# Row statistics and gate maximum moved within the first attention; the experts' offset made in one GpSimd operation

### Which function is being tuned?

```python
x = x + jnp.tanh(g_xattn[0]) * _L0_xattn_ref(_layernorm(x), ctx_1024, ...)
x = x + jnp.tanh(g_ffn[0]) * _L0_ffn_ref(_layernorm(x), ...)
x = x + jnp.tanh(g_xattn[1]) * _L1_xattn_ref(_layernorm(x), ...)
x = x + jnp.tanh(g_ffn[1]) * _L1_ffn_ref(_layernorm(x), ...)

def _layernorm(x, axis=-1, eps=1e-05):
    m = jnp.mean(x, axis=axis, keepdims=True)
    v = jnp.var(x, axis=axis, keepdims=True)
    return (x - m) / jnp.sqrt(v + eps)

def _L0_ffn_ref(x, Wg, bg, We, be):
    probs = jax.nn.softmax(x @ Wg + bg, axis=-1)
    idx = jnp.argmax(probs, axis=-1)
    p = jnp.take_along_axis(probs, idx[..., None], axis=-1)[..., 0]
    e_idx = idx % We.shape[0]
    h = jax.nn.relu(jnp.einsum('bsd,edf->besf', x, We) + be[None, :, None, :])
    onehot = jax.nn.one_hot(e_idx, We.shape[0], dtype=x.dtype)
    return jnp.einsum('besf,bse->bsf', h, onehot) * p[..., None]
```

### What was edited?

In the first attention, the row sums come out of the VectorE operation that adds the attention to the rows, GpSimd makes minus the mean of them, and ScalarE sums the squares of the centred rows; `bn_stats` and `bn_aggr` go. ScalarE squares tiles 0 to 2 at the end of an iteration and tile 3 in the next one. The gate's maximum comes out of the operation that adds its bias, so `max` goes. For the experts, GpSimd makes the offset of a row in one operation from mean and scale instead of two. Cut to its core (lines with # name the place):

```diff
+FAR = 3.0e38
...
-        stats1, moments1 = mem.sbuf("stats1", [P, TILES, 6]), mem.sbuf("moments1", [P, TILES, 2])
+        row_sum1, square_sum1, spread1, minus_mean1 = [mem.sbuf(n, [P, TILES]) for n in (
+            "row_sum1", "square_sum1", "spread1", "minus_mean1")]
+        square1 = mem.sbuf("square1", [P, 2, D])
...
         # attend_and_route, scalar engine
+            def square_of(b, odd, i):
+                n = TILES * b + i
+                act.wait_ge(S["mean1_made"], n + 1)
+                wait_apart(act, S["squared1"], n - 1, passed)
+                act.activation(square1[:, i % 2], x1[:, odd, i, 0:D], ACT.Square, bias=minus_mean1[:, i:i + 1],
+                               accum_out=square_sum1[:, i:i + 1]).then_inc(S["squared1"], 1)
...
                 if route:
                     routed_hi(r, 1)
+                    square_of(p, 1 - odd, 3)
...
                 if route:
                     gate_mass(p, 3)
+                if attend:
+                    square_of(b, odd, 0)
+                    square_of(b, odd, 1)
                 if attend and not prefetch:
-                    for e in HI[:3]:
-                        expert_hi(e)
+                    expert_hi(HI[0])
+                    expert_hi(HI[1])
+                if attend:
+                    square_of(b, odd, 2)
+                if attend and not prefetch:
+                    expert_hi(HI[2])
...
         # attend_and_route, vector engine
             def gate_logits(uses, b, i):
                 n, bank = uses["gate", i]
-                dve.wait_ge(S["sum_ready"], n + 1)
-
                 wait(dve, S["massed"], TILES * b + max(i - 1, 0))
-                dve.tensor_tensor(logits[:, i % 2, :], sums[:, bank, :], bg_row[:], ALU.add
-                                  ).then_inc(S["sum_done"], 1)
+                wait_apart(dve, S["sum_ready"], n + 1, passed)
+                dve.tensor_tensor_reduce(logits[:, i % 2, :], sums[:, bank, :], bg_row[:], 1.0, -FAR, ALU.add, ALU.max,
+                                         accum_out=best[:, i:i + 1]).then_inc(S["sum_done"], 1)
                 return n + 1
 
             def gate_best(b, i, logits_at):
-                n = TILES * b + i + 1
                 wait_apart(dve, S["sum_done"], logits_at, passed)
-                dve.max(best[:, i, :], logits[:, i % 2, :]).then_inc(S["best_made"], 1)
-                dve.wait_ge(S["best_made"], n)
-                dve.tensor_scalar(minus_best[:, i:i + 1], best[:, i, 0:1], -1.0, None, ALU.mult
+                dve.tensor_scalar(minus_best[:, i:i + 1], best[:, i:i + 1], -1.0, None, ALU.mult
                                   ).then_inc(S["best_turned"], 1)
-                dve.max_index(best_at[:, i, :], best[:, i, :], logits[:, i % 2, :]).then_inc(S["best_found"], 1)
+                dve.max_index(best_at[:, i, :], best[:, i:i + 1].broadcast_to([P, 8]), logits[:, i % 2, :]
+                              ).then_inc(S["best_found"], 1)
...
             # add_up
+                if i == 0:
+                    wait_apart(dve, S["xn1_ready"], TILES * b, passed)
                 dve.scalar_tensor_tensor(x1[:, odd, i, 0:D], sums[:, bank, :], consts["gates"][:, 0:1], x[odd][:, i, :],
-                                         ALU.mult, ALU.add).then_inc(S["sum_done"], 1)
-                if i == 0:
-                    wait(dve, S["xn1_ready"], TILES * b)
-                dve.wait_ge(S["sum_done"], n + 1)
-                dve.bn_stats(stats1[:, i, :], x1[:, odd, i, 0:D]).then_inc(S["stats1_made"], 1)
-                wait_apart(dve, S["stats1_made"], TILES * b + i + 1, passed)
-                dve.bn_aggr(moments1[:, i, :], stats1[:, i, :]).then_inc(S["moments1_made"], 1)
+                                         ALU.mult, ALU.add, accum_out=row_sum1[:, i:i + 1]).then_inc(S["sum_done"], 1)
...
         # attend_and_route, GpSimd
+            def mean_routed(uses, b, i):
+                wait_apart(pool, S["sum_done"], uses["back", i][0] + 1, passed)
+                pool.tensor_scalar(minus_mean1[:, i:i + 1], row_sum1[:, i:i + 1], -1.0 / D, None, ALU.mult
+                                   ).then_inc(S["mean1_made"], 1)
+
             def normalize_routed(b, odd, i):
                 n = TILES * b + i + 1
-                wait_apart(pool, S["moments1_made"], n, passed)
-                pool.tensor_scalar(spread1[:, i:i + 1], moments1[:, i, 1:2], EPS, None, ALU.add).then_inc(S["spread1_made"], 1)
-                pool.tensor_scalar(minus_mean1[:, i:i + 1], moments1[:, i, 0:1], -1.0, None, ALU.mult).then_inc(S["mean1_turned"], 1)
+                wait_apart(pool, S["squared1"], n, passed)
+                pool.tensor_scalar(spread1[:, i:i + 1], square_sum1[:, i:i + 1], 1.0 / D, EPS, ALU.mult, ALU.add
+                                   ).then_inc(S["spread1_made"], 1)
...
                 if attend:
+                    mean_routed(s, b, 0)
                     for i in range(TILES):
+                        if i + 1 < TILES:
+                            mean_routed(s, b, i + 1)
                         normalize_routed(b, odd, i)
...
         # run_experts, GpSimd
-                pool.tensor_scalar(minus_mean[:], moments[:, 0:1], -1.0, None, ALU.mult).then_inc(mean_turned, 1)
                 pool.wait_ge(spread_made, n + 1)
                 pool.tensor_tensor(x[k][:, D:D + 1], spread[:], half[:], ALU.pow).then_inc(istd_made, 1)
-                pool.wait_ge(mean_turned, n + 1)
-                pool.wait_ge(istd_made, n + 1)
-                pool.tensor_tensor(x[k][:, D + 1:D + 2], minus_mean[:], x[k][:, D:D + 1], ALU.mult).then_inc(offset_made, 1)
+                wait_apart(pool, istd_made, n + 1, passed)
+                pool.tensor_scalar(x[k][:, D + 1:D + 2], moments[:, 0:1], x[k][:, D:D + 1], -1.0, ALU.mult, ALU.mult
+                                   ).then_inc(offset_made, 1)
```

More of the change, by code:

```diff
@@ L627, in attend_and_route @@
         x1 = mem.sbuf("x1", [P, 2, TILES, ROW])
-        stats1, moments1 = mem.sbuf("stats1", [P, TILES, 6]), mem.sbuf("moments1", [P, TILES, 2])
-        spread1, minus_mean1 = mem.sbuf("spread1", [P, TILES]), mem.sbuf("minus_mean1", [P, TILES])
+        row_sum1, square_sum1, spread1, minus_mean1 = [mem.sbuf(n, [P, TILES]) for n in (
+            "row_sum1", "square_sum1", "spread1", "minus_mean1")]
+        square1 = mem.sbuf("square1", [P, 2, D])
         xn1 = mem.sbuf("xn1", [P, TILES, D])
@@ L632, in attend_and_route @@
         logits = mem.sbuf("logits", [P, 2, D])
-        best, minus_best = mem.sbuf("best", [P, TILES, 8]), mem.sbuf("minus_best", [P, TILES])
+        best, minus_best = mem.sbuf("best", [P, TILES]), mem.sbuf("minus_best", [P, TILES])
         best_at = mem.sbuf("best_at", [P, TILES, 8], U32)
@@ L652, in attend_and_route @@
             "k_loaded0", "k_loaded1", "v_loaded", "filled", "scales_kept", "sum_ready", "sum_done", "turn_ready", "turn_done", "x_hi", "q_hi", "scored", "shifted", "weighed", "inverted", "v_ready", "out_hi",
-            "stats1_made", "moments1_made", "spread1_made", "mean1_turned", "istd1_made", "offset1_made",
-            "xn1_ready", "x1_hi", "best_made", "best_turned", "best_found", "massed", "expert_read",
+            "mean1_made", "squared1", "spread1_made", "istd1_made", "offset1_made",
+            "xn1_ready", "x1_hi", "best_turned", "best_found", "massed", "expert_read",
             "expert_made", "one_hot_made", "chance_made", "token_kept", "rank_picked", "rank_summed", "placed",
@@ L1300, in add_bias @@
                                        ).then_inc(S["x_biased"], 1)
+            def mean_routed(uses, b, i):
+                wait_apart(pool, S["sum_done"], uses["back", i][0] + 1, passed)
+                pool.tensor_scalar(minus_mean1[:, i:i + 1], row_sum1[:, i:i + 1], -1.0 / D, None, ALU.mult
+                                   ).then_inc(S["mean1_made"], 1)
             def normalize_routed(b, odd, i):
                 n = TILES * b + i + 1
-                wait_apart(pool, S["moments1_made"], n, passed)
-                pool.tensor_scalar(spread1[:, i:i + 1], moments1[:, i, 1:2], EPS, None, ALU.add).then_inc(S["spread1_made"], 1)
-                pool.tensor_scalar(minus_mean1[:, i:i + 1], moments1[:, i, 0:1], -1.0, None, ALU.mult).then_inc(S["mean1_turned"], 1)
+                wait_apart(pool, S["squared1"], n, passed)
+                pool.tensor_scalar(spread1[:, i:i + 1], square_sum1[:, i:i + 1], 1.0 / D, EPS, ALU.mult, ALU.add
+                                   ).then_inc(S["spread1_made"], 1)
                 pool.wait_ge(S["spread1_made"], n)
                 pool.tensor_tensor(x1[:, odd, i, D:D + 1], spread1[:, i:i + 1], half[:, 0:1], ALU.pow).then_inc(S["istd1_made"], 1)
-                pool.wait_ge(S["mean1_turned"], n)
                 pool.wait_ge(S["istd1_made"], n)
@@ L1364, in run_experts @@
         stats, moments = mem.sbuf("stats", [P, 6]), mem.sbuf("moments", [P, 2])
```

(6 more changed lines are left out.)

### What does the profiler show before the change?

One profiled execution on the slowest core, in us unless ns is written; L12 is line 12 of the kernel. 1 busy time (PEld: TensorE's weight loads), 2 busy tenths in 40 slices (PEclk: granted clock), 3 DMA queues, 4 the chain that ended last, 5 costly groups with the idle time before them and its releaser, 6 DMA issues. The chain is left out here.

```text
span 1570.5 us, 26284 instructions
## 1 busy us (share of the span) xinstructions
PE 1427.4 (91%) x7479; PEld 1047.1 (67%) x7490; DVE 1178.6 (75%) x2230; ACT 727.9 (46%) x1583; POOL 685.5 (44%) x1134
## 2 busy tenths in 40 slices
PE   7999978988999999999899998649999974999598
PEld 6888855666676776777677675437777753676365
DVE  5587635878888788888887886658777761899698
ACT  3321124534455544545344455335555532677554
POOL 0023342255234554333453332726666663454486
PEclk9999979999999999999999998869999997999799
DMA  6889750111112122101122103457787856664055
GB/s 208 241 283 319 246 187 9 44 67 73 39 42 72 66 72 72 66 19 66 66 72 72 45 34 135 154 176 219 233 229 227 233 169 212 202 211 115 31 204 202
DMA packets 105732, 213.40 MB, mean 136 GB/s; under 512 B 9728, under 2 KB 24064, under 8 KB 105664
## 3 DMA queue, kind: packets, MB, share of 16 engines
q1 hardware_dynamic: 94864, 176.96, 36.3%
q0 software_dynamic: 10800, 35.60, 5.8%
HBM read 132.34 MB, written 80.19 MB: 135 GB/s over the span
## 5 line engine op out<-in xcount | busy, mean ns | idle before, releaser
L943 ACT ACTIVATE attend_weights<-attend_score,attend_shift 120x512 f32<-120x512 f32 x256 | 172.8, 693 | 67.5 <-DVE attend_shift L1059 67.4
L1305 POOL TENSOR_SCALAR attend_spread<-attend_moments 128x1 f32<-128x1 f32 x64 | 17.0, 266 | 415.6 <-DVE attend_moments L1152 414.4
L925 ACT ACTIVATE attend_x_t_hi<-attend_turns 128x512 fp32r<-128x512 f32 x128 | 74.8, 600 | 189.0 <-PE attend_turns L782 188.9
L1059 DVE TENSOR_REDUCE attend_shift<-attend_score 120x4 f32<-120x2048 f32 x64 | 146.1, 2284 | 3.7 <-PE attend_score L819 3.7
L1031 DVE TENSOR_TENSOR attend_x_t_lo<-attend_turns,attend_x_t_hi 128x512 fp32r<-128x512 f32 x128 | 86.6, 688 | 54.4 <-ACT attend_x_t_hi L925 53.3
L119 PE MATMUL experts_sums<-expert_w,experts_x_t_lo 128*128 x284 | 120.0, 423 | 0.7 <-DVE experts_x_t_lo L1453 0.3
L121 PE MATMUL experts_sums<-expert_w,experts_x_t_hi 128*128 x284 | 112.9, 398 | 0.0
L120 PE MATMUL experts_sums<-expert_w,experts_x_t_hi 128*128 x284 | 112.9, 397 | 0.0
L119 PE MATMUL attend_sums<-wg_hi,attend_x_t_lo 128*128 128x512 f32 x256 | 106.7, 417 | 5.2 <-DVE attend_x_t_lo L1031 5.2
L119 PE MATMUL attend_sums<-attend_x_t_hi,wq_lo 128*128 128x512 f32 x256 | 106.5, 416 | 1.4 <-DVE attend_x_t_lo L1031 1.4
L119 PE MATMUL attend_sums<-wo_hi,attend_out_t_lo 128*128 128x512 f32 x256 | 103.9, 406 | 2.7 <-DVE attend_out_t_lo L1052 2.7
(11 more groups left out here) (281 smaller groups left out, 3986.3 us busy)
## 6 DMA issues: line engine op xcount, KB each, us to landing
experts_x<-routed SPq DMA_DIRECT2D x71, 258.0 KB, 3.6
experts_bias<-in_L_ffn_be SPq DMA_DIRECT2D x71, 256.0 KB, 4.1
x<-results SPq DMA_DIRECT2D x16, 1028.0 KB, 7.8
attend_x<-in_x SPq DMA_DIRECT2D x16, 1024.0 KB, 5.6
out_x<-x SPq DMA_DIRECT2D x32, 512.0 KB, 2.8
raw<-in_x SPq DMA_DIRECT2D x8, 1024.0 KB, 8.3
prepare_raw<-in_x SPq DMA_DIRECT2D x8, 1024.0 KB, 7.5
expert_raw<-in_L_ffn_We SPq DMA_DIRECT2D x8, 1024.0 KB, 6.7
```

What stands on the lines that cost most here:

```text
L925: act.activation(out, turns[:, bank], ACT.Copy).then_inc(S[done], 1)
L943: act.activation(weights[0:KEYS, m % 2, g, :], score[0:KEYS, g, :], ACT.Exp, bias=shift[0:KEYS, m % 2, g:g + 1], accum_out=total[0:KEYS, m ...
L1059: dve.tensor_reduce(shift[0:KEYS, m % 2, :], score[0:KEYS], AX_X, ALU.max, negate=True).then_inc(S["shifted"], 1)
L1305: pool.tensor_scalar(spread1[:, i:i + 1], moments1[:, i, 1:2], EPS, None, ALU.add).then_inc(S["spread1_made"], 1)
```

### How long did it take before?

| what | before |
|---|---|
| median of 3 runs | 1562.54 us (1555.75 to 1563.16) |
| profiled execution, its own time | 1572.39 us |
| its span | 1570.5 us |
| PE busy | 1427.4 us (91%) |
| DVE busy | 1178.6 us (75%) |
| ACT busy | 727.9 us (46%) |
| POOL busy | 685.5 us (44%) |
| granted TensorE clock, mean | 0.954 |

### What did the forecast say?

The prediction took TensorE to bound both the attention and the experts. From 1562.5 us it took 18 for stalls and 5 for the lighter VectorE, added about 2 for a longer chain: 1542 us, 1530 to 1559 in 8 of 10 cases.

### Faster or slower?

The edit saved 1.3% of the run time.

| | before | after |
|---|---|---|
| median | 1559.14 us (4 runs, 1551.26 to 1563.16) | 1541.93 us (4 runs, 1538.43 to 1542.34) |
| ratio | | 0.987 (95% interval 0.983 to 0.991) |
| profiled execution, its span | 1572.39 us, 1570.5 us | 1542.00 us, 1540.2 us |
| PE, DVE, ACT, POOL busy | 1427.4, 1178.6, 727.9, 685.5 us | 1418.4, 1059.5, 776.3, 673.7 us |

A forecast was written before the change was run, and what follows sets the result against it.

The forecast's parts named there:

- The main cause: Steady attention: `v_shared` of head group 1 falls among the scatters instead of GpSimd's blocking operations, and the stalls vanish: -18 us.
- Its size, -18 us: Attention: 26 us of stall, about four cases; by 4.96 of 7.04 some 18 us of TensorE's time, all saved.
- Which part ends them: Attention: mainly tile 3 squared in the next iteration, GpSimd's normalizations and bias additions 4 us later; `v_shared` slightly earlier.
- The lighter VectorE, -5 us: Attention: `bn_stats` and `max` removed, mostly buying nothing; a few tenths of a us per iteration, some 5 us.
- the end of the stage: End of the attention stage: the change may give 1 or 2 us there.
- The longer chain to the second tile's normalized rows, +2 us: Attention: the longer chain over GpSimd and ScalarE to `xn1` of tile 1 loses about 2 us.
- The experts: the step that failed: Experts: TensorE is busy 49.96 us of 50, so GpSimd's shorter offset is worth nothing countable.
- The other side: Attention: later bias additions meet `v_shared` of head group 2; ten of sixteen iterations losing 4.96 us each give 1590 us.

### Why was the prediction right, and in which step it was wrong?

**The total.** 1542 us were forecast, 1530 to 1559 in 8 of 10 cases, and 1541.93 measured. The agreement to 0.1 us is luck: the stalls were taken for some 5 us too much, and the experts' gain of 4.9 us was put at nothing. The main mechanism held all the same: the larger part of the gain is the end of rare stalls in the attention, worth 12.7 us of the median.

**The main cause: the stalls of the shared values end.** The prediction said that VectorE's `v_shared` of head group 1 collided with GpSimd's row of normalizations and bias additions, that the change brings GpSimd about 4 us later and this multiplication slightly earlier, and that the stalls vanish. (`v_shared` multiplies the values of four heads by their shares; the normalizations and additions are eight GpSimd operations back to back that prepare the next batch.) The traces show each of these: GpSimd's row begins 13.1 us behind the load of the next batch instead of 9.2, the multiplication 9.7 us instead of 10.3, and the longest of it in the attention takes 0.62 us where four had taken 3.6 to 7.0 us. That it is not the lighter VectorE is shown by the kernel before with this multiplication alone moved ahead of the gate's first tile: VectorE has all its work, and the longest took 0.90 us. That it is a collision of the two engines is shown by a multiplication put into the changed kernel where GpSimd adds the bias: read by nobody and waiting for nothing, it took 3.4 to 3.6 us in 13 iterations instead of 0.28, to the end of GpSimd's row each time, and the kernel 1588.11 us. The Trainium skill says, in "SBUF — State Buffer", section "Who interferes with whom", that a VectorE instruction with two SBUF inputs contends with a GpSimd instruction that reads SBUF; the trace agrees: the multiplication, with both inputs in SBUF, was held up, while operations with one input from PSUM kept their 0.68 us beside the same row (at 660.64 us in the kernel after). In the Trainium skill, same page, section "Terms", the shared ports are held for one whole instruction. The ten short meetings of before fit that, 0.67 to 1.01 us to the next change of operation; the four long ones and the 13 of the added multiplication lasted over several GpSimd instructions in a row, and there the measurement decides.

**Its size, -18 us.** In the profiled execution of before the stalls cost 22.9 us, in the median of its runs 12.7: with the row statistics alone, no stall and periods otherwise as before, the kernel takes 1551.33 us against 1564.06. Two errors went opposite ways. The prediction counted 4.96 us of TensorE's time for a stall of 7.04 us, but the period with that stall was 54.02 us long instead of 46.2, 7.8 us more: the loop paid for the whole stall. And the number of stalls was taken from one profiled execution, 10 us longer than the median that the sum began with. Before, each iteration drew a lot: ten of 14 collisions cost only 0.4 to 0.7 us. Runs of before spread over 13 us, those of the changed kernel over 4.

**Which part ends them.** The prediction put it down mainly to the later squares of tile 3. That is one way of two. With the gate's maximum alone changed, GpSimd's row stays where it was, the multiplication comes half a us earlier in relation to it, and the long stalls are gone too: 1545.16 us. Either half of the attention's change does it, and so their gains don't add: with both halves and the experts as before the kernel took 1545.72 us. Beside the gate's maximum the row statistics, which the prediction held for the more important part, are worth nothing measurable.

**The lighter VectorE, -5 us.** Periods went from 46.24 us undisturbed to 45.94, 0.3 x 15 = 4.5 us: as forecast. It is the gate's part, 0.2 us a period, and that part alone also shortens the end of the stage by some 3.5 us; the statistics alone left the period at 46.24. With both, the end of the stage gained 1.2 us, within the 1 to 2 forecast.

**The longer chain to the second tile's normalized rows, +2 us.** It did not show in the loop, but at the end of the stage, and in about this size: from the last load to the first expert matmul it takes 142.2 us with the gate's maximum alone and 144.5 with the statistics too. TensorE waits there once, 5.3 us, for the second tile's normalized rows. GpSimd makes them only behind the mean of the third tile, and for that it waits 3.6 us for VectorE's row sum.

**The experts: the step that failed.** The prediction held GpSimd's shorter offset for "worth nothing I can count", since TensorE was busy 49.96 us of 50 there. It is worth 4.9 us: with the two operations put back into the changed kernel, the experts' matmuls take 242.3 us instead of 237.4, and the kernel 1545.72 us (in another set of runs than the 1541.93, so the stage is the better measure). In steady tiles GpSimd set the pace: it went from one tile's scale, offset and result DMA to the next without a wait for another engine, 3.43 us a tile, where TensorE needs 3.23 when it waits for nothing. VectorE's `bn_aggr`, which makes mean and variance of a row, stood 0.75 us for GpSimd's offset, and behind it in VectorE's order stands the low part that TensorE multiplies next. The shorter offset brought GpSimd to 3.37 us a tile, still slower than TensorE. TensorE's busy column hid the 0.2 us because in the trace each matmul lasts 0.40 us while the next starts 0.23 us later: the overlap covers a short gap. GpSimd's column of the kernel before, 33.82 us of 50, hid it too: the 0.80 us between offset and DMA, in every tile, count as idle.

**The other side.** That later bias additions meet the shared values of head group 2 did not happen: in one iteration they end at 664.2 us and the multiplication starts at 665.54. From the third iteration on they end 1.3 to 1.6 us before it each time. The added multiplication shows that this was the right thing to fear, 1588 us for 13 such meetings.

### What carries over to other kernels?

When an instruction of VectorE has a median of 0.29 us and a longest of 7 us, look at what GpSimd does beside it before counting work: moving one of the two by half a us can be worth more than removing an operation, and a move for that purpose has to be priced by what it delays (moving the shared values ahead of the gate's first tile ended the stalls and won only 0.24%). A busy share near 100% for TensorE does not prove that TensorE sets the pace: compare the distance from tile to tile with the shortest that occurs, and look for an engine that goes from one tile's work to the next without a wait, even if a third of its time counts as idle. A saving taken from one profiled execution with rare stalls should be scaled to the spread of the runs. And two changes that end the same stalls should be measured one at a time: here either would have done.

### What did the runs show of the hardware?

- A VectorE multiplication of 120x128 numbers with both inputs in SBUF, started while GpSimd adds 128x512 tiles back to back, waited for the whole rest of the row: 3.4 to 3.6 us instead of 0.28, 13 times of 13. In the kernel before one such multiplication waited 3.61 us, to the end of the row; in the kernel with the gate's maximum alone changed one got in after 0.49 us. Started in GpSimd's row of `tensor_scalar` operations, it got in at the next change of operation in most cases (0.3 to 1.0 us) and in three of 13 iterations of one execution waited 6.25 to 7.04 us for all that followed. What decides between the two is open; it was not tried.
- GpSimd's indirect DMA of a tile of results took 1.14 us and began 0.80 us behind the last operation on GpSimd that it needs, in nearly every tile; these 0.80 us count as idle.
- The maximum over 512 columns costs almost nothing inside the addition: 691 ns and 83 ns for reading it out, where addition and `max` took 684 and 685 ns. The row sum behind `scalar_tensor_tensor` likewise: 750 ns against 749 and another 83 ns.
